# A decoder kernel whose first cross attention is rebuilt, with its inputs prepared during self attention

**Profiler page.** The page is one execution under the profiler, slowest core; times in us unless marked ns, Lnnn a source line. Parts: engine busy times, 40 slices in busy tenths (PEclk is TensorE's granted clock), DMA queues, the critical chain, the costliest instruction groups (busy, mean ns, idle before and its releaser), DMA issues. The chain is left out here.

```text
span 2177.0 us, 52954 instructions
## 1 busy us (share of the span) xinstructions
PE 1971.8 (91%) x18311; PEld 1402.0 (64%) x18311; DVE 1444.8 (66%) x3032; ACT 1142.9 (52%) x2079; POOL 773.3 (36%) x737
## 2 busy tenths in 40 slices
PE   7999689999979999999997999989999999994764
PEld 6999556667644444444445774458888888883543
DVE  5777589999944445545546964447777777774575
ACT  5777468888843333333335643345566666652233
POOL 1111256666623333333333420014444444441120
PEclk9999779999989999999999989999999999995776
DMA  4522300000014112111110007752222222221002
GB/s 170 146 39 39 81 19 8 7 9 7 3 39 159 45 78 78 42 75 78 73 45 1 0 2 299 304 189 86 85 84 84 76 82 84 84 61 50 1 9 69
DMA packets 124598, 157.09 MB, mean 72 GB/s; under 512 B 6556, under 2 KB 112284, under 8 KB 114716
## 3 DMA queue, kind: packets, MB, share of 16 engines
q1 hardware_dynamic: 123804, 155.67, 22.0%
q10 hardware_dynamic: 720, 0.46, 0.1%
HBM read 107.06 MB, written 49.05 MB: 72 GB/s over the span
## 5 line engine op out<-in xcount | busy, mean ns | idle before, releaser
L1485 POOL TENSOR_TENSOR e_pn<-e_p,e_rc 128x1232 f32<-128x1232 f32 x64 | 219.6, 3431 | 178.5 <-DVE e_rc L1718 178.5
L849 POOL TENSOR_TENSOR c_gu<-c_tb,c_sg 128x512 f32<-128x512 f32 x128 | 162.1, 1266 | 330.7 <-PE c_ps_y L894 164.1
L983 ACT ACTIVATE c_sg<-c_ps_a 128x512 f32<-128x512 f32 x160 | 95.6, 597 | 238.3 <-PE c_ps_b L879 238.1
L1570 PE MATMUL e_ps<-e_vo,EW 128*128 128x128 f32 x1280 | 175.3, 277 | 2.9 <-ACT EW L1638 2.9
L670 ACT ACTIVATE b_pT<-b_ps_t 77x512 f32<-77x512 f32 x256 | 145.0, 591 | 59.5 <-PE b_ps_t L602 54.7
L1539 PE MATMUL e_ps<-cT,e_g 128*128 (+1 forms) x1024 | 166.8, 296 | 5.2 <-ACT EW L1625 5.2
L878 PE MATMUL c_ps_a<-c_h,w_c_w 128*128 128x512 f32 x320 | 166.7, 603 | 0.0
L1638 ACT ACTIVATE EW<-e_ps 128x512 f32<-128x512 f32 (+1 forms) x192 | 99.9, 523 | 123.6 <-PE e_ps L1559 123.6
L879 PE MATMUL c_ps_b<-c_h,w_c_w 128*128 128x512 f32 x320 | 164.3, 595 | 0.0
L894 PE MATMUL c_ps_y<-c_gu,w_c_w 128*128 128x512 f32 x320 | 163.3, 592 | 0.5 <-POOL c_gu L849 0.5
L1570 PEld LDWEIGHTS e_ps<-e_vo,EW 128*128 128x128 f32 x1280 | 160.3, 193 | 3.8 <-issue 3.8
(11 more groups left out here) (383 smaller groups left out, 4347.9 us busy)
## 6 DMA issues: line engine op xcount, KB each, us to landing
e_vo<-vo_dram SPq DMA_DIRECT2D x64, 640.0 KB, 4.5
vo_dram<-e_vb SPq DMA_DIRECT2D x38, 1024.0 KB, 3.9
c_cb<-cb_dram SPq DMA_DIRECT2D x32, 1024.0 KB, 5.5
XT<-xT_dram SPq DMA_DIRECT2D x1, 3584.0 KB, 12.2
a_xa<-x_dram SPq DMA_DIRECT2D x1, 3584.0 KB, 22.0
sums_dram<-a_xa SPq DMA_DIRECT2D x14, 256.0 KB, 3.7
X<-sums_dram SPq DMA_DIRECT2D x7, 512.0 KB
CTX<-ctx_dram SPq DMA_DIRECT2D x1, 2464.0 KB
```

What stands on the lines that cost most here:

```text
L849: nc.gpsimd.tensor_tensor(gu[:, i % GR, :], tb[:, i % 2, :], sg[:, q, :], ALU.mult).then_inc(gp_sb, 1)
L1485: nc.gpsimd.tensor_tensor(pn[:, s % 2, 0:SC, :], p[:, s % 2].rearrange("p h k -> p k h"), rc[:, s % 2].unsqueeze(1).to_broadcast([S, SC, H ...
L1570: last = nc.tensor.matmul(ps_y[:, 0:D], pT[:, s % 2, j, :], vo[:, s, j, :], start=j == 0, stop=j == PC - 1)
```

**Old kernel.**

| engine | busy in 100 us | busy us of a 5.2 us step |
|---|---|---|
| PE (TensorE) | 94.96 | 4.9 |
| DVE (VectorE) | 92.65 | 4.8 |
| ACT (ScalarE) | 81.15 | 4.2 |
| POOL (GpSimd) | 67.77 | 3.5 |

**Task.**

```python
# 64 batches, 128 queries, 77 keys, 16 heads of 8
v = einsum('nlhd,ed->nlhe', v, Wv)        # values, keys: the context
k = einsum('nlhd,ed->nlhe', k, Wk)
q = einsum('nlhd,ed->nlhe', q, Wq)        # queries: x after the norm
energy = einsum('nqhd,nkhd->nhqk', q, k)
energy = where(mask == 0, -1e20, energy)
attention = softmax(energy / sqrt(128), axis=3)
out = einsum('nhql,nlhd->nqhd', attention, v).reshape(N, q_len, 128)
return out @ Wo.T + bo
```

**Patch.** In phase B the probabilities of the 16 heads lie one behind the other (1232 columns, filled up to 1280) and are transposed in 10 blocks of 128 columns, copied in 3 copies (512, 512 and 256 columns), and multiplied in 13 pieces with a context that the host lays out block by block and that is brought for each batch. VectorE subtracts the maximum for 12 heads only; for the 4 heads of the last bank ScalarE takes the exponential straight from PSUM with the negated maximum as bias, one instruction a head, which also writes the sum. GpSimd adds the two halves of each of the 12 heads' rows, and VectorE sums these shorter rows. The copy of the attended values moves from ScalarE to VectorE, and output product and residual come one step later. The masks, the two product weights and the first contexts are made ready in phase A; the sums of phase A's last four steps go from SBUF straight to `st.X` by eight transfers.

```diff
             sp.wait_ge(p_sb, FIRST + 2)
+            for dst, src in second:
+                sp.dma_start(dst, src).then_inc(second_in, 16)
             for dst, src in later:
                 sp.dma_start(dst, src).then_inc(later_in, 16)
-            parts = [slice(8 * i, 8 * i + 8) for i in range(N // 8 - 1)] + [slice(N - 8, N - 4), slice(N - 4, N)]
+            parts = [slice(8 * i, 8 * i + 8) for i in range(N // 8 - 1)] + [slice(N - 8, N - 4)]
             for i, part in enumerate(parts):
                 store(part)
                 bring(i, part)
+            for n in range(N - 4, N):
+                sp.wait_ge(r_sb, n + 1)
+                for j in range(2):
+                    sp.dma_start(st.X[2 * n + j:2 * n + j + 1], xa[64 * j:64 * j + 64, n, :]).then_inc(direct, 16)
             sp.wait_ge(back_in, 16 * len(parts))
+            sp.wait_ge(direct, 16 * 8)
             sp.wait_ge(later_in, 16 * len(later))
 
         @block.gpsimd
@@ -287,6 +295,9 @@
                 if plan.has(n + 2):
                     features(n + 2, s)
             plan.run(act, step)
+            act.wait_ge(bw_ps, 1)
+            nc.scalar.activation(st.GT[:], ps_q[:, 0:D], ACT.Copy, scale=b_scale)
+            nc.scalar.activation(st.WVO[:], ps_q[:, D:2 * D], ACT.Copy)
             act.wait_ge(var_sb, 1)
             nc.scalar.activation(mstd[:], mv[:], ACT.Sqrt).then_inc(std_sb, 1)
 
@@ -369,6 +380,10 @@
                 if plan.has(n - 1):
                     attend(n - 1, 1 - s)
             plan.run(pe, step)
+            pe.wait_ge(second_in, 16 * len(second))
+            done(pe, f_sb, N - 1)
+            nc.tensor.matmul(ps_q[:, 0:D], st.w["b_wk"][:], st.w["b_wq"][:], start=True, stop=True)
+            nc.tensor.matmul(ps_q[:, D:2 * D], st.w["b_wv"][:], st.w["b_woT"][:], start=True, stop=True).then_inc(bw_ps, 1)
             pe.wait_ge(m_sb, 4)
             for i in range(2):
                 nc.tensor.matmul(ps_v[:, T * i:T * i + T], mbd[:, i].rearrange("p n j -> p (n j)"), half[:], start=True,
...
+                    four = slice(16 * (n - N + 2), 16 * (n - N + 2) + 16)
+                    nc.vector.tensor_scalar(st.MB[:, four, :], st.KM[:, four, :], 0.0, -1e20, ALU.is_equal, ALU.mult)
+                if isinstance(n, int) and n == N + 1:
+                    nc.vector.tensor_copy(st.IDB[:], st.ident[:])
             plan.run(dve, step)
             done(dve, st_sb, N - 1)
...
 
+def attended():
+
+
+    last = lambda t: -(-308 * (t + 1) // 128)
+    chunks = [list(range(308 * t // 128, last(t))) for t in range(4)]
+    return [(c[i], t, i == 0, i == len(c) - 1) for i in range(max(map(len, chunks))) for t, c in enumerate(chunks) if i < len(c)]
...
+    PB, HK = 10, H * SC
+    TG = ((0, 4), (4, 8), (8, 10))
+    VH = 12
+    PIECES = attended()
...
+        ct = st.CT
...
-        p = f.sb("p", [S, 4, H, SC])
+        p = f.sb("p", [S, 4, PB * 128])
...
-        vpad = f.sb("vpad", [128, 2, 544])
-        pT = f.sb("pT", [128, 2, 4, 4, S])
+        hs = f.sb("hs", [S, 2, VH, SC // 2 + 1])
+        vb = f.sb("vb", [128, 4, len(PIECES) * 32])
+        pT = f.sb("pT", [128, 2, PB, S])
...
-        ps_t = f.ps("ps_t", [SC, 2, 512])
+        ps_t = f.ps("ps_t", [128, 2, 512])
...
+                sp.dma_start(vb[:, s, :], src).then_inc(vb_in[s], 16)
+
             def step(n, s):
-                if s % 2 == 0 and plan.has(n + 4):
-                    if isinstance(n, int) and n == -4:
-                        context(0, 0)
-                        for i in range(MC):
-                            w = N // MC
-                            sp.dma_start(km[:, w * i:w * i + w, :], dram["kmask"][:, w * i:w * i + w, :]).then_inc(km_in[i], 16)
-                            if i == 0:
-                                context(2, 2)
-                    elif not (isinstance(n, int) and n == -2):
-                        context(n + 4, s)
+                if s % 2 == 0 and plan.has(n + 4) and not (isinstance(n, int) and n < 0):
+                    context(n + 4, s)
+                if plan.has(n):
+                    values(n, s)
             plan.run(sp, step)
 
         @block.gpsimd
         def _(pool):
 
-            nc.gpsimd.memset(vpad[:], 0.0).then_inc(cst, 1)
-            nc.gpsimd.memset(pT[:], 0.0).then_inc(cst, 1)
-            pool.wait_ge(cst, 2)
+            nc.gpsimd.memset(p[:, :, HK:PB * 128], 0.0).then_inc(cst, 1)
 
             def bias(n, s):
                 done(pool, xs_sb, n)
...
+            def halves(n, s):
+                done(pool, p_sb, n)
+                done(pool, rs_sb, n - 2)
+                ph = p[:, s, 0:VH * SC].rearrange("p (h k) -> p h k", k=SC)
+                half = SC // 2
+                nc.gpsimd.tensor_tensor(hs[:, s % 2, :, 0:half], ph[:, :, 0:half], ph[:, :, half:2 * half], ALU.add)
+                nc.gpsimd.tensor_copy(hs[:, s % 2, :, half:half + 1], ph[:, :, 2 * half:SC]).then_inc(hs_sb, 1)
+
             def normalize(n, s):
                 done(pool, rc_sb, n)
-                nc.gpsimd.tensor_tensor(p[:, s], p[:, s], rc[:, s % 2].unsqueeze(2).to_broadcast([S, H, SC]),
+                ph = p[:, s, 0:HK].rearrange("p (h k) -> p h k", k=SC)
+                nc.gpsimd.tensor_tensor(ph, ph, rc[:, s % 2].unsqueeze(2).to_broadcast([S, H, SC]),
                                         ALU.mult).then_inc(pn_sb, 1)
-
-            def values(n, s):
-                done(pool, o_ps, n - 2)
-                dst = vpad[0:SC, s % 2, :].rearrange("p (j w) -> p j w", w=136)[:, :, 0:128].rearrange("p j (g w) -> p j g w", w=32)
-                src = st.CTX[:, n, :].rearrange("p (g j d) -> p j g d", j=4, d=HD)
-                nc.gpsimd.tensor_copy(dst[:, :, :, 0:HD], src).then_inc(v_sb, 1)
 
             def step(n, s):
                 if plan.has(n + 2):
                     keys(n + 2, (s + 2) % 4)
+                if plan.has(n - 1):
+                    halves(n - 1, (s - 1) % 4)
                 if plan.has(n - 2):
                     normalize(n - 2, (s - 2) % 4)
-                if plan.has(n - 3):
-                    values(n - 3, (s - 3) % 4)
                 if plan.has(n + 4):
                     bias(n + 4, s)
             plan.run(pool, step)
...
-                pe.wait_ge(ct_in[s // 2], 4 * n + (16 - 4 * s))
+                if not isinstance(n, int) or n >= 4:
+                    pe.wait_ge(ct_in[s // 2], 4 * n - 4 * s)
...
+            def masks(n, s):
+                done(pe, sub_sb, n - 1)
+                for r in range(4):
+                    if r == 3:
+                        done(pe, e3_sb, n - 1)
+                    nc.tensor.matmul(ps_s[:, r, 0:4 * SC], identb[:], mb[:, n, :].unsqueeze(1).to_broadcast([S, 4, SC]),
+                                     start=True, stop=False)
...
+
             def scores(n, s):
-                pe.wait_ge(mb_sb, min(n // (N // MC) + 1, MC) if isinstance(n, int) else MC)
                 done(pe, x_sb, n)
                 done(pe, kbd_sb, n)
-                done(pe, sub_sb, n - 1)
-                for r in range(4):
-                    nc.tensor.matmul(ps_s[:, r, 0:4 * SC], identb[:], mb[:, n, :].unsqueeze(1).to_broadcast([S, 4, SC]),
-                                     start=True, stop=False)
                 for r in range(4):
                     last = nc.tensor.matmul(ps_s[:, r, 0:4 * SC], xT[32 * r:32 * r + 32, s, :],
                                             kbd[32 * r:32 * r + 32, s % 2].rearrange("p j k -> p (j k)"), start=False, stop=True)
                     last.then_inc(s_ps, 1)
 
-            def turn_p(n, s, j):
-                if j == 0:
+            def turn_p(n, s, c):
+                if c == 0:
                     done(pe, pn_sb, n)
-                if not isinstance(n, int) or 4 * n + j >= 2:
-                    pe.wait_ge(t_sb, n * 4 + (j - 1))
-                for g in range(4):
-                    last = nc.tensor.transpose(ps_t[:, j % 2, S * g:S * g + S], p[:, s, 4 * g + j, :], st.ident[:])
+                if not isinstance(n, int) or 3 * n + c >= 2:
+                    pe.wait_ge(t_sb, n * 3 + (c - 1))
+                a, b = TG[c]
+                for j in range(a, b):
+                    last = nc.tensor.transpose(ps_t[:, (3 * s + c) % 2, S * (j - a):S * (j - a) + S], p[:, s, 128 * j:128 * j + 128],
+                                               st.ident[:])
                 last.then_inc(t_ps, 1)
 
             def attend(n, s):
-                done(pe, v_sb, n)
+                pe.wait_ge(vb_in[s], 4 * n + (16 - 4 * s))
                 done(pe, r_sb, n - 1)
-                pe.wait_ge(t_sb, n * 4 + 4)
-                for j in range(4):
-                    for g in range(4):
-                        last = nc.tensor.matmul(ps_o[32 * g:32 * g + 32, 0:S], vpad[:, s % 2, 128 * j + 32 * g:128 * j + 32 * g + 32],
-                                                pT[:, s % 2, j, g, :], start=j == 0, stop=j == 3)
-                last.then_inc(o_ps, 1)
```

(179 more changed lines are left out.)

3 lines of the change are left out of this document (added).

**Effect.** New time over old: 0.9827, so faster.

The changed kernel takes 2147.99 us (median of 4, 2146.15 to 2148.94), the kernel before 2185.59 us beside it. The ratio is 0.9827, 95% interval 0.981 to 0.9844: 37.6 us or 1.7% faster. The profiled execution took 2146.15 us, its span is 2144.4 us, 32.6 us shorter than the span before.

A forecast was written before the change was run, and what follows sets the result against it. The prediction took a circle through ScalarE's exponentials and the last bank's mask to set phase B's step at 4.95 us. Gains of 16 + 10 less costs of 2 and 1 gave 23 us less, 2161 us, range 2138 to 2184 us.

The forecast's parts named there:

- VectorE's work in a step: Phase B: VectorE's busy time a step falls from 4.8 to about 3.9 us through shorter subtraction and sum.
- What was busy before: Middle of phase B: a step takes 5.2 us, PE and VectorE both about 95% busy; afterwards PE no longer limits.
- The new step: Phase B's loop: 4.95 us a step instead of 5.2, 64 x 0.25 = 16 us less.
- the circle: Phase B's last bank: maximum, exponentials, mask, output product, scores and waits close in 4.3 to 5.1 us.
- The exponentials: ScalarE in phase B: four with a bias at 0.3 to 0.5 us each, 1.2 to 2.0 us a step.
- Mask, output product and scores with their waits: Phase B, last bank: 1.4 us for the three, plus waits of 0.3 us.
- GpSimd's load: Phase B: 468 columns more cost about 1.1 us, 0.3 goes; 3.5 us a step become about 4.4.
- The change of phase: Between phase A's last statistics and phase B's first scores, 15.7 us before: 10 us less.
- the 2 us: Phase A: preparing the masks there costs 2 us more.
- The drain: End of phase B: the longer drain costs 1 us.
- The other side: Phase B: exponentials with sum take 0.7 us each, circle about 5.7 us, kernel 2209 us; slower has chance 0.10.

**Why the prediction was right, and where its sizes were off.**

The kernel was forecast at 2161 us, 23 us faster, within 2138 to 2184; it took 2147.99 us, 37.6 us faster. The direction and the mechanism held; the terms were too small.

**Main cause.** The loop of the first cross attention was held by VectorE, with TensorE and ScalarE close behind, and the change takes work from VectorE and TensorE at once and leaves ScalarE no more than it had: the mean step fell from 5.24 to 4.85 us, 24.7 of the 32.6 us by which the two profiled spans differ. By the busy shares from 400 to 500 us, VectorE's work in a step fell from 4.9 to 4.1 us, TensorE's from 5.0 to 4.5, ScalarE's from 4.3 to 4.1, and GpSimd's rose from 3.6 to 4.5. It takes both halves. With the dense transposes alone (VectorE's work as before) the kernel gained 5.9 us and the step was 5.28 us; with VectorE's relief alone (16 transposes and products as before) it gained 9.1 us at 5.14 us a step; with both it gained 37.6 us. Either half also had the shorter change of phase (7.6 and 7.3 us from the end of phase A's statistics to the first scores, 15.5 before), so that in the steps the first lost 3 us and the second gained 6.

**What was busy before.** It was said that TensorE and VectorE were both near full, and that the step after the change would be set by something else. That held, though VectorE's work in a step was forecast at 3.9 us and was 4.1: the sum of the shorter rows took 630 ns, and scaled by its columns it would have taken 541. TensorE, 95% busy before, could lose 13 of each 100 us without any gain while VectorE kept its work. The Trainium skill, Perfetto Trace Analysis, section Identifying the Most-Contended Engine, says to take the engine of highest occupancy first and warns that the busy share of TensorE's products is no good measure of how near it is to its limit. The traces are in line with the warning: 94.96 us in 100 before, and 81.55 with no shorter step once the transposes were packed. On the first point, the engine of the highest share was TensorE, and relieving it alone brought 0.3% and no shorter step; relieving VectorE alone brought 0.4%, as two other engines stood right behind it.

**The new step.** It was forecast at 4.95 us from a circle of maximum, the four exponentials (1.2 to 2.0 us), mask, output product and scores, and came at 4.85. This is the term that was mis-sized: 16 us were forecast, 24.7 measured. About 2.5 of the missing 8.7 us come from taking the step before as 5.2 and not 5.24 us, the rest from 4.95 against 4.85. Three things were off in the circle. The exponentials were priced by a 128-column activation of 486 ns; they took 0.30 us from head to head, 1.2 us in all, which is hardly more than the subtraction of 1.12 us beside them. Mask, output product and scores with their waits took 1.80 us to the next maximum (447.60 to 449.40 us), where 1.4 and some of 0.3 us of waits were put. And the exponentials' own time isn't what lengthens the longer steps. There the last bank's mask does wait for them, 0.45 us, as forecast; but they begin 0.69 us after the end of the maximum (441.20 to 441.89 us in the changed kernel's profile), behind ScalarE's copies. With 1.2 us for the exponentials the forecast's own sum is 4.3 us, below every step of the loop, so that 4.95 came near 4.85 is in part luck: one term too large stood against a wait that wasn't in the sum. The loop alternates between about 4.66 us, set by maximum, subtraction, mask, output product and scores, and 5.00 us, set by a way through GpSimd and ScalarE: bias, keys, half sums, normalizing, then transposes, copies and exponentials. With most of GpSimd's half sums left out all steps of the loop became 4.64 to 4.70 us (4.69 on average over the phase); with the mask products left out the mean stayed at 4.81; with both left out it was 4.60, not the 4.25 to 4.45 expected, and what holds it there, a third circle of ScalarE's copies ahead of its exponentials, is read from the trace and not tested. GpSimd's load was forecast nearly rightly (4.4 us a step; measured 92% of 4.85, 4.5 us), but not taken as a limit.

**The change of phase.** Ten us less were forecast there and 2 us more in phase A for the masks. From the end of the statistics to the first scores it was 7.05 us less. 4.4 of them are phase B's own start, without the mask's transfer, the weights and two memsets on the way (which of these counted how much wasn't tested); 2.7 are the wait for the last rows, which came back (5.63 against 2.69 us) when these rows took the way by HBM again. The masks cost nearly nothing: from the statistics of a step at 242.06 us to those of the last at 252.91 it was 10.85 us before, and 10.99 us (243.13 to 254.12) with the four mask instructions of 0.78 us between them, since VectorE had idle time there. The 10 us were too many by 3, the 2 us by nearly all.

**The drain.** One us more was forecast for the longer pipeline. From the last scores to the last statistics it was 2.3 us less: the last batches need fewer transposes and copies too. With the dense transposes alone it was 2.5 us less, with VectorE's relief alone 0.4.

**The other side.** A slower kernel was feared if an exponential with its sum took 0.7 us. It took 0.30 us from head to head, and with either half of the change left out the kernel still ended below the time before.

The profiled spans explain 32.6 of the 37.6 us. The rest is spread between executions: the profiled one of the kernel before, 2178.81 us, was the fastest of that kernel on record. Part of the spread is phase A, whose code is the same in six of the traces (the changed kernel and five variants that differ only in phase B): its last statistics began anywhere from 254.12 to 258.59 us. Nearly all of that is there by the fifth of 64 steps. The statistics of the fifth step began at 51.29 us in the changed kernel and at 55.41 us with VectorE's relief alone, and from there to the last it was 202.83 and 203.18 us (202.65 before). It goes with the granted TensorE clock from 30 to 60 us: 1.00 in the kernel before (fifth statistics at 50.26 us), 0.96 in the changed kernel, 0.85 with the relief alone, and 0.84 to 0.95 in the other four. Of the 1.48 us by which phase A's last statistics ended later in the changed kernel's trace, 1.03 are there by the fifth step, ahead of the masks. Whether the change adds something in these first 50 us isn't shown: there is one trace of the kernel before, and six with the changed phase A that differ by 4.1 us there among themselves. Why the clock differs stays open.

**What to carry to other kernels.**

Where three engines of a loop are each 81 to 95% busy, as here, relief of one can be worth next to nothing, and the worth of a part can't be read from a trial of that part alone: here 3 us lost and 6 us gained in the steps became 24.7 us gained together. After such a change, look for circles, not for the busiest engine: write down the time from one maximum to the next, see whether steps alternate, and follow in the longer one what ended each wait. Work put into an engine's idle time at the end of another phase was nearly free here (four masks of 0.78 us for 0.14 us), and a transfer that only the barrier waits for was worth shortening (2.9 us).

**What the runs showed that was not expected.**

- A ScalarE activation that also gives a sum has a second instruction behind it, 238 ns long, that overlaps the next activation: four heads of 77 columns took 1.2 us, not 4 x (354 + 238) ns = 2.4 us.
- Eight transfers within SBUF, 32 KB each, each into a single partition, landed in 5.3 us (median; 3.0 to 6.2), longer than the 3.1 us of a store of 128 KB to HBM in the same stretch. They are still the shorter way, since nothing has to come back.
- Leaving work out of a circle that isn't the only one moves waits, not time: 0.7 us of mask products a step gave 0.03 us a step.
